# A decoder layer on one core: FFN weights loaded and split in the convolution's last row group, the FFN's normalisation on ScalarE and its bias on VectorE

### Which function is being tuned?

```python
x = x + attention(layernorm(x))                       # x: (16, 512, 1024) float32
x = x + gated_long_convolution(layernorm(x), context)
x = x + ffn(layernorm(x))

def ffn(x):                                           # weight (1024, 1024), bias (1024,)
    scale = max(max(abs(x)) / 448, 1e-7)              # one scale for the whole tensor
    x_q = float32(float8_e4m3fn(x / scale))
    return x_q @ (weight * weight_scale).T + bias
```

### What was edited?

The identity matrix is loaded once, ahead of all stages. The float32 weights have no buffer of their own any more: in the last row group of the convolution they are loaded into buffers of it that are then free, and ScalarE and VectorE split them there. GpSimd takes the power -1/2 row by row in the convolution, in place of once for all rows at the start of the FFN. In the FFN, ScalarE normalises three tiles ahead (its list is: copy turned tile n, normalise tile n+3), and VectorE adds the bias into the loaded tile itself; GpSimd does no more than a memset. A tile's buffer is then read until its result is made, and the load of tile n+3 waits for the result of tile n-1.

```diff
 # convolution, sync queue, last group only
+            def load_weights():
+                sp.wait_ge(v_filled, nh)
+                sp.wait_ge(sk_filled, nh)
...
+                for n, k in enumerate(W_ORDER):
+                    if n == 4:
+                        sp.wait_ge(lo_done, NMADE * nh)
+                    sp.dma_start(w_rows[k], weight_T[k * P:(k + 1) * P, :]).then_inc(w_in[k], 16)
...
-                if h < 4:
-                    for k in range(2 * h, 2 * h + 2):
-                        sp.dma_start(w_T[:, k, :], weight_T[k * P:(k + 1) * P, :]).then_inc(w_in, 16)
+                if not has_next:
+                    load_weights()
 # convolution, GpSimd, each group
+            def norm_scale2(h):
+                pool.wait_ge(var2_done, h + 1)
+                nc.gpsimd.tensor_tensor(moments[:, h, 1:2], var2[:, 1:2], mhalf[:, :], ALU.pow).then_inc(rstd2_done, 1)
 # convolution, ScalarE: 8 of these between the last group's operations
+            def scale_weights(k):
+                act.wait_ge(w_in[k], 16)
+                nc.scalar.activation(w_hi[:, k, :], w_rows[k], ACT.Copy, scale=wscale[:, :]).then_inc(w_hi_done, 1)
 # convolution, VectorE: 8 of these between the last group's gates
+            def split_weights(n):
+                k = W_ORDER[n]
+                dve.wait_ge(w_hi_done, n + 1)
+                nc.vector.scalar_tensor_tensor(out=w_lo[:, k, :], in0=w_rows[k], scalar=wscale[:, :], in1=w_hi[:, k, :],
+                                               op0=ALU.mult, op1=ALU.subtract).then_inc(w_lo_done, 1)
 # FFN, sync queue
             def tile(n, quad, r):
                 if n_static(n) is None or n + NT3 < nt:
-                    wait(sp, xb_done, n)
-                    wait(sp, xq_done, n)
+                    wait(sp, res_done, n)
                     sp.dma_start(xt[:, (r + NT3) % 4, :], x2[n + NT3]).then_inc(x_in[(r + NT3) % 4], 16)
                 sp.wait_ge(res_done, n + 1)
                 sp.dma_start(rows_out[n], res[:, r % 2, :]).then_inc(stored[r % 2], 16)
 # FFN, GpSimd
-            nc.gpsimd.tensor_tensor(rstd[:, 0:nt], moments[:, 0:nt, 1], mhalf[:, 0:nt], ALU.pow).then_inc(rstd_done, 1)
...
-            def tile(n, quad, r):
-                pool.wait_ge(x_in[r], 16 * (quad + 1))
-                wait(pool, res_done, n - 1)
-                nc.gpsimd.tensor_tensor(xb[:, r % 2, :], xt[:, r, :], bias_all[:, :], ALU.add).then_inc(xb_done, 1)
 # FFN, ScalarE
-            for k in range(ND):
-                nc.scalar.activation(w_hi[:, k, :], w_T[:, k, :], ACT.Copy, scale=wscale[:, 1:2]).then_inc(w_hi_done, 1)
+            def normalise(n, quad, r):
+                act.wait_ge(x_in[r], 16 * (quad + 1))
+                wait(act, xq_done, n - 1)
+                nc.scalar.activation(zt[:, r % 2, :], xt[:, r, :], ACT.Identity, bias=shift[:, bass.ds(n, 1)],
+                                     scale=gain[:, bass.ds(n, 1)]).then_inc(z_done, 1)
...
+            normalise(0, 0, 0)
+            normalise(1, 0, 1)
+            normalise(2, 0, 2)
+
+            def evacuate(n, r):
                 act.wait_ge(tr_done, n + 1)
                 wait(act, mm_done, n - 1)
                 nc.scalar.activation(xqT[:, r % 2, :, :], bankT[r % 2][:, :, :], ACT.Copy).then_inc(xqT_done, 1)
 
+            def tile(n, quad, r):
+                evacuate(n, r)
+                if n_static(n) is None or n + 3 < nt:
+                    normalise(n + 3, quad + (r + 3) // 4, (r + 3) % 4)
 # FFN, VectorE
-            def quantise(n, quad, r):
-                dve.wait_ge(x_in[r], 16 * (quad + 1))
-                s = Count(n * 3)
-                nc.vector.tensor_scalar(zt[:, r % 2, :], xt[:, r, :], moments[:, n, 0:1], gain[:, bass.ds(n, 1)], ALU.subtract, ALU.mult).then_inc(z_step, 1)
-                dve.wait_ge(z_step, s.next() + 1)
+            def quantise(n, r):
+                dve.wait_ge(z_done, n + 1)
+                s = Count(n * 2)
...
+            def add_bias(n, r):
+                if n_static(n) == 0:
+                    dve.wait_ge(bias_in, 16)
+                dve.wait_ge(z_done, n + 1)
+                nc.vector.tensor_tensor(xt[:, r, :], xt[:, r, :], bias_all[:, :], ALU.add).then_inc(xb_done, 1)
...
             def tile(n, quad, r):
                 if n_static(n) is None or n + 2 < nt:
-                    quantise(n + 2, quad + (r + 2) // 4, (r + 2) % 4)
+                    quantise(n + 2, (r + 2) % 4)
+                    add_bias(n + 2, (r + 2) % 4)
                 dve.wait_ge(mm_done, n + 1)
...
                 nc.vector.scalar_tensor_tensor(out=res[:, r % 2, :], in0=acc[r % 2][:, :, :].rearrange("p a n -> p (a n)"), scalar=1.0 / W_S,
-                                               in1=xb[:, r % 2, :], op0=ALU.mult, op1=ALU.add).then_inc(res_done, 1)
+                                               in1=xt[:, r, :], op0=ALU.mult, op1=ALU.add).then_inc(res_done, 1)
```

More of the change, by code:

```diff
@@ L118, with attention_phase @@
 XT_AT = {(5, 3): 0, (6, 0): 1, (6, 1): 2, (6, 2): 3, (6, 3): 4, (7, 0): 5, (7, 1): 6, (7, 2): 7}
-def attention_phase(nc, x, Wq, Wk, Wv, memory, memory_norm, memory_weight, ident_in, k_pad, toeplitz, toe_done, x1, nb):
+def attention_phase(nc, x, Wq, Wk, Wv, memory, memory_norm, memory_weight, ident, k_pad, toeplitz, toe_done, x1, nb):
     with ExitStack() as ctx:
@@ L128, in sem @@
             return ctx.enter_context(nc.semaphore(name))
-        ident = sb("a_ident", [P, P])
         w_hi = sb("a_w_hi", [P, ND, E_ALL], F16)
@@ L228, in _ @@
         def _(sp):
-            sp.dma_start(ident[:, :], ident_in).then_inc(const_in, 16)
             sp.dma_start(mixw[:, 0:1], memory_weight.rearrange("(a n) -> a n", a=1).to_broadcast([P, 1])).then_inc(const_in, 16)
@@ L340, in _ @@
         def _(pe):
-            pe.wait_ge(const_in, 16 * 6)
+            pe.wait_ge(const_in, 16 * 5)
             pe.wait_ge(ready, 3)
@@ L534, in _ @@
         def _(act):
-            act.wait_ge(const_in, 16 * 6)
+            act.wait_ge(const_in, 16 * 5)
             nc.scalar.activation(mixw[:, 1:2], mixw[:, 0:1], ACT.Exp, scale=-1.0).then_inc(mix_exp, 1)
@@ L761, in _, with filter_phase @@
             loop_first_last(dve, nb, 1, batch)
-def filter_phase(nc, k, k_pad):
+def filter_phase(nc, k, k_pad, ident, ident_in):
     with (
@@ L771, in filter_phase @@
         nc.semaphore("f_in") as k_in,
+        nc.semaphore("f_id_in") as id_in,
         nc.semaphore("f_split") as split,
@@ L789, in _ @@
         def _(sp):
+            sp.dma_start(ident[:, :], ident_in).then_inc(id_in, 16)
             sp.dma_start(kf[:, P:P + D], k).then_inc(k_in, 16)
@@ L794, in _ @@
             sp.wait_ge(k_out, 32)
+            sp.wait_ge(id_in, 16)
 def copy_toeplitz(sp, k_pad, toeplitz, toe_done, h):
@@ L810, with conv_phase @@
 NY = 2 * ND
-def conv_phase(nc, x1, ctx_in, ctx_T, k_pad, toeplitz, toe_done, skip, ident_in, group_in, x2, absmax, moments, weight_T, w_T, w_in, nh):
+W_ORDER = [4, 5, 6, 7, 0, 1, 2, 3]
+def conv_phase(nc, x1, ctx_in, ctx_T, k_pad, toeplitz, toe_done, skip, ident, group_in, x2, absmax, moments, weight_T, weight_scale, w_hi, w_lo, nh):
     NL = D // P
@@ L829, in sem @@
             return ctx.enter_context(nc.semaphore(name))
-        ident = sb("c_ident", [P, P])
         group = sb("c_group", [P, P])
@@ L849, in conv_phase @@
         dev = sb("c_dev", [P, D])
+        wscale = sb("c_wscale", [P, 1])
         sums = sb("c_sums", [P, 2])
@@ L852, in conv_phase @@
         var = sb("c_var", [P, 2])
+        var2 = sb("c_var2", [P, 2])
         mhalf = sb("c_mhalf", [P, 1])
@@ L890, in conv_phase @@
         max_done = sem("c_max_done")
+        var2_done = sem("c_var2_done")
+        rstd2_done = sem("c_rstd2_done")
+        w_in = [sem(f"c_w_in{i}") for i in range(ND)]
+        w_hi_done = sem("c_w_hi_done")
+        w_lo_done = sem("c_w_lo_done")
+        wscale_done = sem("c_wscale_done")
         block = ctx.enter_context(nc.Block())
@@ L908, in split @@
             return h * NMADE + SPLIT.index(name) + 1
+        w_rows = [u[:, 0, :], u[:, 1, :], u[:, 2, :], u[:, 3, :], vh[:, :], wv[:, :], xr[:, 0, :], xr[:, 1, :]]
         @block.sync
         def _(sp):
-            sp.dma_start(ident[:, :], ident_in).then_inc(const_in, 16)
+            sp.dma_start(wscale[:, :], weight_scale.to_broadcast([P, 1])).then_inc(const_in, 16)
             sp.dma_start(group[:, :], group_in).then_inc(const_in, 16)
@@ L934, in _ @@
             load_filter(0, 0)
+            def load_weights():
+                sp.wait_ge(v_filled, nh)
+                sp.wait_ge(sk_filled, nh)
+                for i in range(2):
+                    sp.wait_ge(x2_out[i], 16 * (nh // 4))
+                for n, k in enumerate(W_ORDER):
+                    if n == 4:
+                        sp.wait_ge(lo_done, NMADE * nh)
+                    sp.dma_start(w_rows[k], weight_T[k * P:(k + 1) * P, :]).then_inc(w_in[k], 16)
             def channel(h, quad, r, has_prev, has_next, ahead):
@@ L1017, in channel @@
```

(142 more changed lines are left out.)

### What does the profiler show before the change?

How to read it: one execution, slowest core, us unless ns; L and a number is a source line. 1 busy time by engine, 2 the same in 40 slices (tenths; PEclk the granted TensorE clock), 3 DMA queues, 4 the chain that set the end, 5 groups by cost and what they waited for, 6 DMA issues and landing times. The chain is left out here.

```text
span 7020.2 us, 106059 instructions
## 1 busy us (share of the span) xinstructions
PE 6702.3 (95%) x35172; PEld 3065.8 (44%) x35172; DVE 5530.8 (79%) x7167; ACT 2850.0 (41%) x3716; POOL 3599.0 (51%) x1884
## 2 busy tenths in 40 slices
PE   6999999999999999999979999999999999998899
PEld 4334443344443444434434444444444444443444
DVE  4667656676566765667679999999999999997998
ACT  2444334443334433344344444444444444443111
POOL 1554434543445433455456666666666666665333
PEclk9999999999999999999989999999999999999999
DMA  3101111011111111110132222222222222221444
GB/s 113 50 29 41 60 60 53 32 36 60 60 55 35 30 59 60 56 50 15 47 92 90 75 82 82 82 82 81 78 80 80 79 73 81 82 81 48 114 131 126
DMA packets 209133, 477.00 MB, mean 68 GB/s; under 512 B 28848, under 2 KB 123824, under 8 KB 208624
## 3 DMA queue, kind: packets, MB, share of 16 engines
q1 hardware_dynamic: 208624, 470.13, 21.5%
HBM read 305.43 MB, written 147.29 MB: 64 GB/s over the span
## 5 line engine op out<-in xcount | busy, mean ns | idle before, releaser
L994 POOL TENSOR_TENSOR c_z<-c_z 128x1024 f32<-128x1024 f32 (+1 forms) x512 | 1093.0, 2135 | 948.7 <-DVE c_z L1248 928.5
L329 POOL TENSOR_TENSOR a_base<-a_base,a_probs 128x1024 f32<-128x1024 f32 x512 | 1203.6, 2382 | 698.3 <-ACT a_probs L591 698.3
L669 DVE TENSOR_REDUCE a_max<-a_ps 128x1 f32<-128x512 f32 x2048 | 1318.3, 683 | 177.1 <-PE a_ps L390 174.1
L1054 PE MATMUL c_y<-c_u_hi,c_toe 128*128 128x512 f16 x3584 | 1359.2, 379 | 8.4 <-DVE c_z L1248 4.8
L1055 PE MATMUL c_y<-c_u_lo,c_toe 128*128 128x512 f16 x3584 | 1359.1, 379 | 0.0
L1056 PE MATMUL c_y<-c_u_hi,c_toe 128*128 128x512 f16 x3584 | 1358.9, 379 | 0.0
L591 ACT ACTIVATE a_probs<-a_score 128x1024 f32<-128x1024 f32 x768 | 785.6, 1024 | 513.0 <-PE a_score L470 475.5
L1240 DVE TENSOR_TENSOR c_u_lo<-c_u,c_u_hi 128x1024 f16<-128x1024 f32 x512 | 871.9, 1712 | 3.0 <-ACT c_u_hi L1145 3.0
L1145 ACT ACTIVATE c_u_hi<-c_u 128x1024 f16<-128x1024 f32 x512 | 540.2, 1055 | 659.1 <-DVE c_u L1222 648.1
L390 PE MATMUL a_ps<-a_ks,a_qs 96*128 96x512 f16 x2048 | 728.8, 387 | 78.2 <-DVE a_max L669 69.9
L1248 DVE TENSOR_TENSOR c_z<-c_y,c_cT 128x512 f32<-128x512 f32 x1024 | 669.1, 677 | 95.1 <-PE c_y L1056 95.1
(11 more groups left out here) (147 smaller groups left out, 10657.1 us busy)
## 6 DMA issues: line engine op xcount, KB each, us to landing
c_toe<-toeplitz_halves SPq DMA_DIRECT2D x64, 704.0 KB, 5.5
a_xin<-in_x SPq DMA_DIRECT2D x16, 2048.0 KB, 7.9
a_xres<-in_x SPq DMA_DIRECT2D x16, 2048.0 KB, 8.2
a_qs<-a_qk_hi SPq DMA_DIRECT2D x512, 64.0 KB, 2.0
x_rows<-a_xres SPq DMA_DIRECT2D x16, 2048.0 KB, 6.8
c_xr<-x_rows SPq DMA_DIRECT2D x64, 512.0 KB, 7.1
c_cT<-in_ctx_T SPq DMA_DIRECT2D x64, 512.0 KB, 3.7
c_cr<-in_ctx SPq DMA_DIRECT2D x64, 512.0 KB, 5.1
```

Of the source, the lines that this page charges most:

```text
L329: nc.gpsimd.tensor_tensor(base[:, g % 2, heads, :], base[:, g % 2, heads, :], block_of(g, t)[:, heads, :], ALU.add).then_inc(added, 1)
L669: nc.vector.reduce_max(maxima[:, g % 2, chunk, c:c + 1], bank[:, :], AX_X).then_inc(freed, 1)
L994: nc.gpsimd.tensor_tensor(zz[:, :, 0:width], zz[:, :, 0:width], zz[:, :, width:2 * width], ALU.add).then_inc(tree_step, 1)
L1054: nc.tensor.matmul(out[:, :], w_hi, hi[:, cols], start=first, stop=False, skip_group_check=True)
```

### How long did it take before?

| what | number |
|---|---|
| median of 3 runs | 7016.6 us |
| the profiled execution's own time, and its span | 7022.02 us, 7020.2 us |
| TensorE busy, share of the span | 6702.3 us, 95% |
| VectorE busy, share of the span | 5530.8 us, 79% |
| GpSimd busy, share of the span | 3599.0 us, 51% |
| ScalarE busy, share of the span | 2850.0 us, 41% |
| last ScalarE operation of the convolution ends | 6471.2 us |
| GpSimd's power over 128x64 at the FFN's start (L1455) | 10.56 us |
| FFN: ScalarE's copy of a turned tile (L1512) | 1.02 us |
| convolution: ScalarE's copy of 128x1024 with bias and scale (L1131) | 1.23 us |
| FFN: load of a tile, issue to landing, least/median/most (L1441) | 5.0 / 5.6 / 5.8 us |

### Faster or slower?

The kernel needs nearly the same time, 0.49% more.

With the change the median is 7047.49 us (7033.41 to 7058.65, 7 runs); the kernel before, run beside it, has 7010.96 us. The ratio is 1.0049, 95% interval 1.0034 to 1.0064: slower, by 24 to 45 us. The profiled execution took 7047.49 us, with a span of 7045.7.

What follows compares the result with a forecast made beforehand. VectorE filled the 7.87 us FFN tile period; after the change a two-tile wait loop would set 8.6. From 7016.6 us, less 25 for the start, plus 44 for the loop: about 7035 us, range 7005 to 7055.

Steps and rivals of the forecast that it cites:

- The start: Start of the FFN: without GpSimd's power and the weight splitting there, first matmuls at about 6487 us, 25 us earlier.
- The work moved into the convolution: Convolution: the splitting fits ScalarE's and VectorE's gaps in the last group; nothing else there moves time over a few us.
- VectorE relieved: Steady FFN: with GpSimd's bias addition gone, the mask returns to 0.69 us and VectorE falls to about 6.3 us a tile.
- The loop: Steady FFN: result, store issue, load, normalisation, copy take 10.3 us, matmuls 6.92; two tiles 17.2 us, 8.6 a tile.
- The sum's term: Steady FFN: 8.6 us a tile against 7.87, 0.73 more for some 60 tiles, adds 44 us.
- The way to the other side: Steady FFN: load 2 us sooner or ScalarE ahead, TensorE's 7.54 us sets period, 6972 us; faster by over 0.3%: chance 0.14.
- Its two terms: Whole kernel: 25 us less from the FFN's start and 44 us more from the longer tile period.

### Why was the prediction right?

The main cause of the outcome: the change puts a wait for a late load ahead of the copy that TensorE needs next, on ScalarE's in-order list. That loop of result, store's issue, load, normalisation, copy and matmuls, two tiles long, made the FFN's tile period 8.66 us where VectorE had held it at 7.88, which is +46.8 us in the traces; the faster start gave 23.7 back. With only the order on ScalarE changed, so that the copy stands ahead of that normalisation, the period was 7.35 us and the kernel took 6955.83 us, against 7047.49 with the change and 7010.83 before.

Point by point:

- *The start, forecast at 25 us less.* Measured 23.7 to the result of tile 1, and, with the start alone changed, 23.7 from the first filter matmul (the convolution's first matmul with the filter) on. The forecast had the first matmuls 12.6 us after the stage's start; they came after 10.8, since the scale and the first load run side by side: with the normalisation they took 4.5 us where 6.0 had been added up. But the first matmuls ran 10.05 us in place of 7.90: TensorE had been busy for 4.2 of the 23 us before them, its granted clock over those was 0.54, nearly all at 1.2 GHz, and over the first matmuls 0.70, between its two levels; over the next tile's it was 1.00, 2.4 GHz. Before the change it was 0.50 over the last 13 us ahead of the first matmuls and 0.90 over these. About 2 us of the gain were lost there.
- *The work moved into the convolution, forecast as free.* It is: from the first filter matmul to the FFN's start it is 2902.8 us before and 2903.5 after. ScalarE and VectorE had the gaps, and the row-wise power takes GpSimd 0.55 us a group where the one for all rows took 10.56 us on the path.
- *VectorE relieved, forecast at about 6.3 us a tile.* Right: the mask fell from 2.72 to 0.68 us, VectorE needs 6.1 us a tile, and it waits for TensorE 1.7 to 3.1 us a tile. The Trainium skill, "SBUF — State Buffer", section "SBUF: two separate sides", says that the pair of ports which VectorE and GpSimd share is an exclusive lock, held for a whole instruction, so that the other blocks and is not merely slowed; on VectorE's side it names operations in a two-port mode and those with two inputs in SBUF. The trace of before agrees in the main: on 61 of 64 tiles the mask began 0.6 to 0.7 us after GpSimd's addition and ended 0.55 us after it, which is less than the 0.68 us that it takes alone. In which mode the mask runs no trace shows.
- *The loop, forecast at 10.3 us from the end of one tile's matmuls to the start of those two tiles on, and 8.6 us a tile.* Measured in the stretch shown 10.0 us, and 8.66 a tile on the mean. The sum's term was 44 us, the traces gave 46.8. The Trainium skill, "Perfetto Trace Analysis", section "Tensor Engine Instruction (MATMUL, LD_WEIGHTS)", calls ScalarE and VectorE strict first-in-first-out engines. ScalarE's timeline agrees: a 1.00 us copy stood behind a 6.3 us wait, though its tile lay ready.
- *The way to the other side, 6972 us, if the load came 2 us sooner or ScalarE ran ahead of it.* It did not happen by itself, but both halves could be made: with the copy put first the kernel took 6955.83 us, with loads a tile earlier 6951.10. In both ScalarE still waited 5.2 us for each load, but the copy was done about 5 us before its matmuls, and not 0.05. The forecast of that case was 16 to 21 us high. About 12 of these come from taking TensorE's own period as 7.54 us, and 6 from a start at 7016.6. The 0.62 us of the transposes and the 6.92 of the matmuls came from a stretch where TensorE had just waited; without a pause a tile's transposes start 0.17 us before the last matmul ahead of them ends, and the period is 7.35.
- *That the load waits for the result because the bias is now added in place* is true of the diff, and not what costs: with a buffer of its own for that sum the kernel took 7042.56 us. The store ahead of the load on the sync queue waits for the same result.

The forecast leaned to near no change or a little slower: 19 us more, 7035 us. Its two terms, as measured, make 23 us (46.8 less 23.7), and the two traced executions differ by 25.5. The medians differ by 36.5, with an interval of 24 to 45, so that the terms account for its lower end; the other 13 us are in no trace, and where they lie is open. The stretch up to the first filter matmul, which differed by 18 us among traces of the same code, could hold them. That the measured median is no more than 12 us above 7035 is in part luck: the sum started from 7016.6 us, the median of 3 runs, and that of 7 is 7010.96.

### What carries over to other kernels?

On an engine that runs its list in order, an operation for a later tile that can wait for a load must not stand ahead of an operation that the bottleneck engine needs next. Work out when that load is issued, what stands ahead of it on its queue, and when it lands; if the answer is later than the bottleneck's next need, move the look-ahead operation one place back or the load one tile forward. The wait for the load need not go: in both cures ScalarE still waited, 5.2 us a load against 6.5, but the wait ended about 5 us before TensorE needed the copy behind it. A change that frees the bottleneck (here VectorE, 7.88 us down to about 6.1) shows its worth only when the next limit is checked too: the same edit with its list in the other order was 55 us faster than the old kernel and not 37 slower.

### What did the runs show of the hardware that was not expected?

- The attention stage is not equally long in every execution of the same code: the first filter matmul, soon after that stage's end, started between 3555.8 and 3573.7 us in the five traces whose attention is the same code, while the stretch from it to the FFN's start varied by about 1 us. The spread goes with the clock: up to that matmul TensorE stood at its lower level for 130 and 133 us in the two traces where it came at 3555.8 and 3560.0, and for 167 to 178 us in the three others and the one before the change, where it came at 3568.8 to 3573.7. The mean granted clock of whole runs goes with their times too: of the 19 runs of the kernel before, those at 0.980 took 7028.33 to 7033.39 us, those at 0.988 took 6999.23 and 7000.07. Differences between single runs of 20 us say nothing here; stretches inside the trace do.
- The transposes of a tile count 0.62 us in the chain after a pause of TensorE and 0.45 when matmuls precede them directly, though each single one shows the same 219 ns. They are no faster: in the timeline the next matmuls start 0.46 us after the first transpose before the change (6701.03 to 6701.49, after a pause) and 0.44 with the copy put first (6708.20 to 6708.64, without one). The chain counts a group up to its shown end, which overlaps the next group's start. The time of a short group of pipelined instructions is best taken from start to start, in a stretch without a gap.
